# Rotary parts of attention: eight heads at once, through DRAM, content stored once

## The chip, the cores and the metric

One core of a Trainium2 chip runs the kernel. The metric is the device time of one launch in microseconds (us). Five engines work at the same time, each through its own list of instructions: PE (TensorE, matrix products), DVE (VectorE), ACT (ScalarE), POOL (GpSimd) and SP (SyncE, which here only issues DMAs). They meet at semaphores; an instruction that waits holds up all that stands behind it on its engine.

## What is computed

A block of a transformer on x of 2 x 1024 tokens x 128 features: latent attention with 16 heads, then a mixture of 8 experts (top 2). Cut to what matters here:

```python
kv_c = rms(ln(x) @ W_kv) * g_kv                 # 32 latents
q_c = ln(x) @ W_q                               # 64 latents
k_content, q_content = heads(kv_c @ W_kdec, 8), heads(q_c @ W_qdec, 8)
v = heads(kv_c @ W_vdec, 8)
k_rope, q_rope = heads(ln(x) @ W_krope, 32), heads(q_c @ W_qrope, 32)
def rope(y):                                    # y1, y2: the halves of 16
    return y * cos + concat([-y2, y1]) * sin    # the same cos, sin for both halves
q = concat([q_content, rope(q_rope)]); k = concat([k_content, rope(k_rope)])
p = softmax(causal(q @ k.T / sqrt(40)))         # 1024 x 1024 for each of 2 x 16 heads
x = x + (p @ v) @ W_o
x = x + moe(ln(x))                              # router, top 2 of 8, silu(g) * u, down
```

## The kernel before

**Stacks.** Scores are made in single precision out of products of split parts: a key or query y is stored as a high part (fp32r) and a low part, and the contraction runs over the rows [high, low, high] of keys against [high, high, low] of queries. For four heads these rows stand in a stack, one half for keys and one for queries (`ks`, `qs`): rows 0 to 95 are three times 32 rotary features, rows 96 to 119 three times 8 content features (`content`), row 120 a row of ones (keys) or the negative row maximum (queries). Two stacks, `stack0` and `stack1`, take turns. A head's columns are its 1024 tokens.

**Units.** Attention runs in 8 units (u = 0 to 7), each of one batch and four heads. A unit has 8 items s (s = 0 to 3: queries of the first half, c = 0, heads 0 to 3; s = 4 to 7: the second half, c = 1), an item has 6 slots k. In a slot PE makes one or two score tiles (L1428), a chunk for the row maxima of work 13 slots ahead (L1407, `max_chunk`), and products with the values (L1442). ACT takes the exponential, DVE reduces the maxima (L1016, L1021), POOL masks. The chunks of unit u + 1 so begin at slot 35 of unit u (s = 5, k = 5), and there PE waits for the stack of u + 1: for its content (`ld_con`) and for the rotary rows, head by head (`ld_stk`). The negated maximum of each item goes into row 120 of the stack by a DMA (`stack<-mrow`) that ACT issues, and the first score of the item waits for it (L1428).

**Rotary parts before.** For unit u + 1, during unit u: PE projects keys and queries of its four heads (32 features x 4 heads = 128 rows), for each half of the tokens twice, as they are and with the halves swapped (`project`, L1335 for keys; L1338 and L1339 for queries). These 8 products stand in slots given by the table `PRODUCTS`, two in each of s = 0 to 3. DVE multiplies each out of PSUM by cos or sin (`rotate`, L969), POOL adds the pair (L592), ACT copies the high part (L740), POOL subtracts it for the low part (L599). Then SP copies from SBUF into the stack, 32 rows of one head at a time: 24 DMAs of 128 KB a unit (`load_rotary`, L443), each step paced by the scores of the running unit. `content` is computed for all heads ahead of the units and stored in DRAM with the high part twice (6 x 128 rows); a load for a unit takes 24 rows of four heads for keys and as many for queries (L434).

**Ahead of unit 0** PE makes latents and the rotary products of unit 0; DVE makes `rotate` for the keys, then the reciprocal of the key norms (L978), the normed latents (L986), `rotate` for the queries, and the low parts of the content (L993, `content_low`). PE's values (L1387) wait for the first of these (`conl`). SP issues in program order: the rotary rows of the keys, `store_content(0)` and `(1)`, the first head's query rows, `load_content(0)`, the rest of the queries. The first max chunk (L1407) waits for that.

**Other work of SP** beside the units: six fills (`slot_x<-empty`, L499, at s = 0 and 1 of units 1 to 3), stores of the attention result, and, at the end of units 4 and 5, loads for the output projection (`r<-attn`, L512) and the store and load of `mid` (L520).

After attention, the experts run (from 434.4 us on).

## Time and profile before

| | us |
|---|---|
| median of 3 runs (579.42, 585.29, 586.14) | 585.29 |
| time of the profiled execution | 584.87 |
| its span | 583.0 |
| PE busy | 512.4 (88%) |
| DVE busy | 379.9 (65%) |
| ACT busy | 305.7 (52%) |
| POOL busy | 251.6 (43%) |
| DMA q1 | 40384 packets, 60.59 MB, 40.2% of 16 engines' span |

The chain that ended last runs on PE for 63% of the span, on DVE for 14%, through DMAs for 7%, ACT and SP's queue for 4% each. In the trace's times the 8 units begin at 71.4, 113.8, 156.6, 199.8, 242.3, 286.7, 343.8 and 394.2 us; what lies ahead of 71.4 us is called the start here. The profile's PEclk is the granted clock of TensorE as a share of its full 2.4 GHz. In the windows a number in brackets counts instructions.

### The profile page before, as it was taken

To read this page: it belongs to the slowest core of one execution; us is meant where nothing else is said; L and a number is where in the kernel's file an instruction comes from. 1 tells how busy PE (TensorE), PEld (TensorE's weight loads), DVE (VectorE), ACT (ScalarE), POOL (GpSimd) and SP (SyncE) were. 2 spreads that over 40 slices of the span, in tenths; PEclk is the share of its full clock that TensorE was granted. 3 is DMA by queue.
4 is the path that set the end of the run, shared out by engine and by line. 5 is a ranking of instruction groups with operands and counts; after the bars stand their busy time and mean duration, and the time that the engine had idled before them with its cause. 6 is when DMAs were issued, how large, how long until landed. Compare 5 with 4: busy or idle time off the path is not lost.

```text
span 583.0 us, 10164 instructions
## 1 busy us (share of the span) xinstructions
PE 512.4 (88%) x2770; PEld 312.0 (54%) x2770; DVE 379.9 (65%) x1083; ACT 305.7 (52%) x755; POOL 251.6 (43%) x428
## 2 busy tenths in 40 slices
PE   1999789899899899999798699899888868999991
PEld 1556344445445445545445363453442758999990
DVE  7351678678688578778478557887842346555652
ACT  2723146736737636737634743475672444666650
POOL 7343046345255245354245114556620016777441
PEclk9975589999999899999999988999978779999996
DMA  5059925817707807618606520468251001153113
GB/s 170 19 133 293 310 58 136 206 23 173 191 6 172 196 2 179 139 22 193 155 10 153 128 53 3 109 138 327 59 152 40 1 15 37 57 157 123 51 52 121
DMA packets 43446, 66.52 MB, mean 114 GB/s; under 512 B 14912, under 2 KB 27456, under 8 KB 43168
## 3 DMA queue, kind: packets, MB, share of 16 engines
q1 hardware_dynamic: 40384, 60.59, 40.2%
q0 software_dynamic: 2496, 5.15, 2.7%
q8 instruction: 25, 0.41, 0.3%
q14 instruction: 29, 0.24, 0.1%
q10 hardware_dynamic: 512, 0.13, 0.1%
HBM read 26.10 MB, written 16.99 MB: 74 GB/s over the span
## 4 chain that ended last, share of the span: by engine, by line
PE 63%; DVE 14%; DMA 7%; issue 6%; SPq 4%; ACT 4%; POOL 1%; ACTq 0%; DVEq 0%; POOLq 0%
PE bank L1407 12%; PE bank L1442 11%; PE bank L1428 9%; PE bank L1335 5%; PE bank L1647 5%; DVE m L1016 4%; DMA stack<-mrow 3%; DVE bank L1021 3%; PE bank L1639 3%; SPq L443 2%; PE bank L1339 2%; ACT probs L791 2%; PE bank L1626 1%; DMA stack<-content 1%; PE bank L1632 1%
## 5 line engine op out<-in xcount | busy, mean ns | idle before, releaser
L791 ACT ACTIVATE probs<-bank 128x512 f32<-128x512 f32 (+3 forms) x384 | 171.6, 491 | 144.8 <-PE bank L1428 142.3
L1407 PE MATMUL bank<-stack 120*128 120x512 f32 (+2 forms) x384 | 152.3, 406 | 16.7 <-DVE m L1021 8.1
L1428 PE MATMUL bank<-stack 121*128 121x512 f32 (+2 forms) x384 | 153.0, 429 | 7.5 <-DMA stack<-mrow 4.7
L680 POOL TENSOR_SCALAR_AFFINE_SELECT probs<-probs 128x128 f32<-128x128 f32 x256 | 73.6, 300 | 142.7 <-ACT probs L791 140.3
L1407 PEld LDWEIGHTS bank<-stack 120*128 120x128 f32 x384 | 74.9, 196 | 100.7 <-DVE m L1021 40.3
L1016 DVE TENSOR_REDUCE m<-bank 128x1 f32<-128x512 f32 x128 | 88.0, 688 | 20.6 <-PE bank L1407 19.9
L1428 PEld LDWEIGHTS bank<-stack 121*128 121x128 f32 x384 | 72.1, 196 | 53.6 <-ACT probs L791 31.3
L1021 DVE CUSTOM_DVE_ANT_0 bank<-bank,mask 128x128 f32<-128x128 f32 (+3 forms) x128 | 62.4, 506 | 34.7 <-PE bank L1407 33.9
L1442 PE MATMUL bank<-probs,vals 128*9 128x512 f32 (+3 forms) x768 | 83.7, 515 | 0.1
L1021 DVE CUSTOM_DVE_ANT_0 bank<-bank,mask,m 128x128 f32<-128x128 f32 (+3 forms) x128 | 71.0, 555 | 14.8 <-PE bank L1407 6.3
L1261 DVE TENSOR_TENSOR hid<-bank,sg 128x352 f32<-128x352 f32 x46 | 24.1, 523 | 34.9 <-ACT sg L908 33.2
L592 POOL TENSOR_TENSOR t<-t,t 128x512 f32<-128x512 f32 x32 | 40.9, 1279 | 3.7 <-DVE t L969 3.6
L1647 PE MATMUL bank<-dw,hT 128*128 (+1 forms) x276 | 39.8, 282 | 0.8 <-DVE ys L1266 0.7
L1335 PE MATMUL bank<-xnT,wkr 128*128 128x512 f32 x64 | 36.0, 653 | 1.7 <-ACT r L805 1.1
L656 POOL DMA_INDIRECT slot_y<-ys,xs_a x16 | 16.1, 1008 | 48.3 <-DVE ys L1266 45.6
L1647 PEld LDWEIGHTS bank<-dw,hT 128*128 128x128 f32 (+1 forms) x276 | 35.7, 197 | 1.4 <-issue 1.2
L1021 DVE DVE_READ_ACCUMULATOR2_ANT m<- 128x1 f32 x256 | 36.2, 141 | 0.0
L648 POOL DMA_INDIRECT slot_x<-xe,slot_i x32 | 31.3, 978 | 9.8 <-issue 7.3
L908 ACT ACTIVATE sg<-bank 128x352 f32<-128x352 f32 x46 | 21.4, 465 | 26.5 <-PE bank L1631 26.5
L599 POOL TENSOR_TENSOR rot_kl<-t,rot_kh 128x512 fp32r<-128x512 f32 x16 | 20.5, 1282 | 29.4 <-ACT rot_kh L740 29.4
L969 DVE TENSOR_TENSOR t<-bank,cos 128x512 f32<-128x512 f32 x32 | 22.1, 689 | 14.5 <-PE bank L1335 13.9
L656 POOL DMA_INDIRECT slot_y<-ys,xs_c x23 | 23.0, 1002 | 19.3 <-DVE ys L1266 18.1
(173 smaller groups left out, 725.5 us busy)
## 6 DMA issues: line engine op xcount, KB each, us to landing
stack<-rot_kh SPq DMA_DIRECT2D x64, 128.0 KB, 2.4
stack<-rot_qh SPq DMA_DIRECT2D x64, 128.0 KB, 2.4
stack<-content SPq DMA_DIRECT2D x16, 384.0 KB
stack<-rot_kl SPq DMA_DIRECT2D x32, 128.0 KB, 2.4
content<-probs SPq DMA_DIRECT2D x8, 512.0 KB, 5.4
stack<-rot_ql SPq DMA_DIRECT2D x32, 128.0 KB, 2.5
gu_in<-gate_up SPq DMA_DIRECT2D x8, 352.0 KB, 6.0
slot_x<-empty SPq DMA_DIRECT2D x4, 520.0 KB, 4.4
```

Source lines behind the costliest of these rows:

```text
L592: pool.tensor_tensor(out=t1[:, i % 3, :], in0=t1[:, i % 3, :], in1=t2[:, :], op=ALU.add).then_inc(s_ready, 1)
L648: pool.indirect_dma_start(out=xs_d[b][:, :], out_offset=bass.IndirectOffsetOnAxis(ap=slot_i[:, b, n:n + 1], axis=0), in_=xe1[:, k, t, :] i ...
L656: pool.indirect_dma_start(out=yc_d[b][:, :], out_offset=bass.IndirectOffsetOnAxis(ap=xs_tile(n)[:, D:D + 1].bitcast(I32), axis=0), in_=ys[ ...
L680: pool.affine_select(out=tri_p, in_=tri_p, compare_op=ALU.is_ge, fill=0.0, base=0, pattern=[[1, P]], channel_multiplier=-1).then_inc(maske ...
L791: act.activation(probs[c][:, j, p_off(c, kt):p_off(c, kt) + width], ST[(before(c, j) + kt) % len(ST)][:, at:at + width], ACT.Exp, scale=SC ...
L1016: dve.tensor_reduce(m4[:, j, t:t + 1], MX[n % len(MX)][:, :], X, ALU.max).then_inc(mx_read, 1)
L1021: dve.tensor_tensor_reduce(at, at, mask[:, CH - width:CH], 1.0, m4[:, j, t:t + 1] if c else NEG, ALU.add, ALU.max, m4[:, j, t:t + 1]).then ...
L1335: mm = pe.matmul(dst[:, :], wkr[:, k, :], xnT[:, t], start=True, stop=True)
L1407: pe.matmul(MX[n % len(MX)][:, 0:width], qs[p][0:QK, j, q0:q0 + P], ks[p][0:QK, j, k0:k0 + width], start=True, stop=True).then_inc(mx_done, 1)
L1428: pe.matmul(ST[n % len(ST)][:, 0:width], ks[p][0:QK + 1, j, P * kt:P * kt + P], qs[p][0:QK + 1, j, q0:q0 + width], start=True, stop=True). ...
L1442: mm = pe.matmul(PV[32 * j:32 * j + VW, CH - width:CH], vals[:, TB * b + kt, HG * g + j, :], probs[c][:, j, p_off(c, kt):p_off(c, kt) + wi ...
L1647: mm = pe.matmul(YB[:, 0:D], hT[0:IT[i], n % 2, P * i:P * i + P], dw[0:IT[i], bass.ds(e * (3 * D) + D * i, D)], start=(i == 0), stop=(i == 2))
```

## The change

Rotary parts are made for a **pair** of units (eight heads, same batch) at once, and PE makes each feature only once. The 128 rows of a product are now one half (16 features) of eight heads; the other half is the second product of the group. A group n = (pair, keys or queries, half of the tokens) has two products h = 0, 1. DVE multiplies each by cos and by sin out of the same bank (4 `rotate` a group), POOL subtracts and adds, ACT and POOL split as before. So a pair has as many products, `rotate`, sums, copies and lows as one unit had.

The results go to DRAM (`rope`): `store_rope(n, i)` writes the four heads of unit i of the pair, 64 rows x 4 parts x 512 columns = 512 KB. `load_rope(v, a)` reads the keys (a = 0) or queries (a = 1) of a unit in two DMAs: 64 rows of 16 KB (1 MB, high and low) and 32 rows of 16 KB (0.5 MB, the part that the stack holds twice). It waits for the stack's last scores and for the stores. PE's `ld_stk` is now one semaphore for all four heads.

`content` is stored once for each part (4 x 128 rows); a load of a unit takes 16 rows and again 8 rows, for keys and for queries.

The tables `PRODUCTS`, `TURNED` (DVE), `SUMS` and `LOWS` (POOL) and `HIGHS` (ACT) now set the slots: an even unit (0, 2, 4) makes groups 0 to 2 of the next pair (keys of both token halves in s = 0 to 3, queries of the first half in s = 5 to 7), an odd unit (1, 3, 5) makes group 3 (queries of the second half, s = 0 and 1). Units 6 and 7 make none. Ahead of unit 0 all four groups of pair 0 are made; the query groups use `stack1`, then idle, as their place (`rotated`).

```diff
-PRODUCTS = {(q // 2, 3 * (q % 2)): q for q in range(8)}
+PAIRS = UNITS // 2
+GROUPS = 4 * PAIRS
+PRODUCTS = [{(0, 3): (0, 0), (1, 1): (0, 1), (2, 0): (1, 0), (2, 4): (1, 1), (5, 5): (2, 0), (6, 3): (2, 1)},
+            {(0, 2): (3, 0), (0, 5): (3, 1)}]
...
-    con = nc.dram_tensor("content", (6, DH * H, B * T), F32, kind="Internal").ap()
+    con = nc.dram_tensor("content", (4, DH * H, B * T), F32, kind="Internal").ap()
+    rope = nc.dram_tensor("rope", (2 * PAIRS, 2, 4 * HG * (R // 2), T), F32, kind="Internal").ap()
...
+        def rotated(n):
+            return qs[1] if n in (2, 3) else rot
...
-                    high_rows = (con[0:3:2], con[3:5])[a][:, :, CH * i:CH * i + CH].rearrange("k p t -> p k t")
-                    sp.dma_start(high_rows, con_h[a][i % 2].rearrange("p (o t) -> p o t", o=1)
-                                 .to_broadcast([P, 2, CH])).then_inc(con_st[a], 16)
-                    sp.dma_start(con[(1, 5)[a], :, CH * i:CH * i + CH], con_l[a][i % 2]).then_inc(con_st[a], 16)
+                    for x, part in enumerate((con_h, con_l)):
+                        sp.dma_start(con[2 * a + x, :, CH * i:CH * i + CH], part[a][i % 2]).then_inc(con_st[a], 16)
...
+                    both, again = ((3 * R, 3 * R + 2 * DH), (3 * R + DH, 3 * R))[a]
+                    dst = (ks, qs)[a][p]
+                    sp.dma_start(dst[both:both + 2 * DH, :, :].bitcast(F32), rows).then_inc(ld_con[p], 16)
+                    sp.dma_start(dst[again:again + DH, :, :].bitcast(F32), rows[0:DH]).then_inc(ld_con[p], 16)
+            def store_rope(n, i):
+                c, cols = n % NC, slice(CH * (n % NC), CH * (n % NC) + CH)
+                sp.wait_ge(l_ready, 2 * n + 2)
+                sp.dma_start(rope[n // NC, i].rearrange("(x r) t -> r x t", x=4)[:, :, cols],
+                             rotated(n)[64 * i:64 * i + 64, :, cols].bitcast(F32)).then_inc(rope_st[i][c], 16)
+            def load_rope(v, a):
+                m, i = v // 2, v % 2
+                wait(sp, st_done, PER_UNIT * (v - 1))
+                for c in range(NC):
+                    sp.wait_ge(rope_st[i][c], 16 * (2 * m + (2 if i else a + 1)))
+                rows = rope[2 * m + a, i].rearrange("(e j) t -> e j t", j=HG)
+                both, again = ((0, 2 * R), (R, 0))[a]
+                dst = (ks, qs)[a][v % 2]
+                sp.dma_start(dst[both:both + 2 * R, :, :].bitcast(F32), rows).then_inc(ld_stk[v % 2], 16)
+                sp.dma_start(dst[again:again + R, :, :].bitcast(F32), rows[0:R]).then_inc(ld_stk[v % 2], 16)
...
-            for j in range(HG):
-                load_rotary(0, j, 0)
+            store_rope(0, 0)
+            store_rope(1, 0)
             store_content(0)
+            load_rope(0, 0)
             store_content(1)
-            load_rotary(0, 0, 1)
+            store_rope(2, 0)
+            store_rope(3, 0)
+            load_content(0)
+            load_rope(0, 1)
             load_latents(2)
             load_latents(3)
+            for n in range(4):
+                store_rope(n, 1)
...
-                    if s == 2 and not last:
-                        load_content(u + 1)
-                    if s == 4 and u < UNITS - 2:
-                        sp.wait_ge(wk_full, 8 * (u + 2))
-                        load_rot(u + 2)
-                    for h in range(2):
-                        n = 2 * s + h - 5
-                        if 0 <= n < 2 * HG and not last:
-                            wait(sp, st_done, PER_UNIT * u + before(s // HG, s % HG) + h * WORK[s // HG] // 2)
-                            load_rotary(u + 1, n % HG, n // HG)
+                    more = not last and next_pair(u) < PAIRS
+                    n = 4 * next_pair(u)
+                    if not last and u % 2 == 0:
+                        if s < 2:
+                            sp.wait_ge(st_done, PER_UNIT * u + 4 * s + 1)
+                            load_rope(u + 1, s)
+                        if s == 2:
+                            sp.wait_ge(st_done, PER_UNIT * u + 4 * s + 1)
+                            load_content(u + 1)
+                        if s in (3, 5) and more:
+                            for i in range(2):
+                                store_rope(n + s // 2 - 1, i)
+                    if not last and u % 2 == 1:
+                        if s == 0:
+                            load_rope(u + 1, 0)
+                            for i in range(2):
+                                store_rope(n + 2, i)
+                        if s == 1:
+                            load_content(u + 1)
+                        if s == 2:
+                            for i in range(2):
+                                store_rope(n + 3, i)
+                        if s == 3:
+                            load_rope(u + 1, 1)
+                        if s == 4 and u < UNITS - 3:
+                            sp.wait_ge(wk_full, 8 * (next_pair(u) + 1))
+                            load_rot(next_pair(u) + 1)
...
+            rotary(0)
+            rotary(1)
             for i in (2, 3):
                 low_latents(i)
+            rotary(2)
+            rotary(3)
...
-            high(0, 0)
-            high(0, 1)
+            for n in range(2):
+                high(n, 0)
+                high(n, 1)
             content_high(0)
-            high(0, 2)
+            high(2, 0)
+            high(2, 1)
             content_high(1)
-            high(0, 3)
+            high(3, 0)
+            high(3, 1)
...
+            def rotate(n, h, k, src):
+                o, c = 2 * n + k, n % NC
+                dst = t2[:, :] if h else t1[:, o % 3, :]
+                tab_r = (cos, sin)[h ^ k]
+                dve.wait_ge(wk_full, 2 * n + h + 1)
+                if h == 0:
+                    wait(dve, l_ready, o - 2)
                 else:
-                    wait(dve, s_ready, 4 * v + i)
+                    wait(dve, s_ready, o)
                 dve.tensor_tensor(out=dst, in0=src[:, :], in1=tab_r[:, CH * c:CH * c + CH],
                                   op=ALU.mult).then_inc(wk_free, 1)
...
-                pe.wait_ge(wk_free, 5 + i)
+                pe.wait_ge(wk_free, 10 + 2 * i)
...
-                        pe.wait_ge(ld_con[p], 32 * (u // 2 + 1))
-                    pe.wait_ge(ld_stk[p][j], 96 * (u // 2 + 1))
+                        pe.wait_ge(ld_con[p], 64 * (u // 2 + 1))
+                        pe.wait_ge(ld_stk[p], 64 * (u // 2 + 1))
...
+                        if next_pair(u) < PAIRS and (s, k) in PRODUCTS[u % 2]:
+                            g, h = PRODUCTS[u % 2][s, k]
+                            n = 4 * next_pair(u) + g
+                            if (g, h) == (0, 0):
+                                pe.wait_ge(ld_wr, 32 * (next_pair(u) + 1))
                                 wait(pe, att_ok, 2 * (u - 1))
-                                if u == G + 1:
-                                    pe.wait_ge(attT_ok, 2)
-                                if u == FREE:
-                                    pe.wait_ge(x2T_ok, 2)
-                            if q == 4:
-                                pe.wait_ge(wql_ok, u + 2)
-                            if (u, q) == (FREE, 1):
-                                pe.wait_ge(route, 2)
-                            if (u, q) == (FREE, 6):
-                                pe.wait_ge(route, 18)
-                            pe.wait_ge(wk_free, 8 * (u + 1) + q)
-                            project(u + 1, q, WK)
+                            if (g, h) == (2, 0):
+                                pe.wait_ge(wql_ok, next_pair(u) + 1)
+                                wait(pe, att_ok, 2 * u)
+                            if u == G + 1:
+                                pe.wait_ge(attT_ok, 2)
+                            pe.wait_ge(wk_free, 4 * n + 2 * h)
+                            project(n, h, WK)
...
-def partners(w):
-    halves = w.reshape(w.shape[0], H, 2, R // 2)
-    return np.stack([w, halves[:, :, ::-1].reshape(w.shape)], 1)
+def by_half(w):
+    w = w.reshape(w.shape[0], 2, 2, HG, 2, R // 2).transpose(0, 4, 1, 2, 5, 3)
+    return w.reshape(w.shape[0], 2, -1)
```

SP's queue from the latents on to the first loads for unit 1, before (`probs1` holds the content's parts, `rot_kh`, `rot_kl`, `rot_qh`, `rot_ql` the rotary parts; the eight rows of `stack0<-rot_k*` ahead of the first row are left out):

```order
L421 DMA content<-probs1_75 128x2x512
L423 DMA content<-probs1_75 128x512
L443 DMA stack0_56<-rot_qh_60 32x1024 x2
L443 DMA stack0_56<-rot_ql_61 32x1024
L411 DMA qcT_50<-probs0_74 64x512 x2
L402 DMA wkr_66<-w_kr 128x2x128
L403 DMA wqr_67<-w_qr 128x2x128
L434 DMA stack0_56<-content 24x4x1024 x2
L443 DMA stack0_56<-rot_qh_60 32x1024 x2
L443 DMA stack0_56<-rot_ql_61 32x1024
L443 DMA stack0_56<-rot_qh_60 32x1024 x2
L443 DMA stack0_56<-rot_ql_61 32x1024
```

And now (`rot` and `stack1` hold the rotary parts of keys and of queries):

```order
L477 DMA rope<-rot_58 64x4x512 x2
L456 DMA content<-probs1_72 128x512 x4
L489 DMA stack0_56<-rope 64x4096
L490 DMA stack0_56<-rope 32x4096
L456 DMA content<-probs1_72 128x512 x4
L477 DMA rope<-stack1_57 64x4x512 x2
L470 DMA stack0_56<-content 16x4x1024
L471 DMA stack0_56<-content 8x4x1024
L470 DMA stack0_56<-content 16x4x1024
L471 DMA stack0_56<-content 8x4x1024
L489 DMA stack0_56<-rope 64x4096
L490 DMA stack0_56<-rope 32x4096
```

The rotary rows of the keys stood ahead of all content stores, straight from SBUF. Now their load stands behind the first four content stores; `load_content(0)` stands behind all content stores of the batch, and behind two stores of query parts; the queries' load comes last.

SP's queue through unit 1 before, with the loads for unit 2 (the rotary copies go on in the same way, 24 in all, with the loads of weights between them):

```order
L499 DMA slot_x0<-empty 16x8320 x2
L434 DMA stack0_56<-content 24x4x1024 x2
L443 DMA stack0_56<-rot_kh_58 32x1024
L443 DMA stack0_56<-rot_kl_59 32x1024
L443 DMA stack0_56<-rot_kh_58 32x1024 x2
L443 DMA stack0_56<-rot_kl_59 32x1024
```

And now, where the stores of the pair's query groups and the two fills stand between the loads:

```order
L489 DMA stack0_56<-rope 64x4096
L490 DMA stack0_56<-rope 32x4096
L477 DMA rope<-rot_58 64x4x512 x2
L563 DMA slot_x0<-empty 16x8320
L470 DMA stack0_56<-content 16x4x1024
L471 DMA stack0_56<-content 8x4x1024
L470 DMA stack0_56<-content 16x4x1024
L471 DMA stack0_56<-content 8x4x1024
L563 DMA slot_x0<-empty 16x8320
L477 DMA rope<-rot_58 64x4x512 x2
L489 DMA stack0_56<-rope 64x4096
L490 DMA stack0_56<-rope 32x4096
```

The loads of a unit are now few and large. In an odd unit the queries' load stands behind two pairs of stores, two fills and the content; the second pair of stores is of parts made in that same unit.

DVE ahead of unit 0 before, from the first `rotate` to `content_low`, with the semaphores that each waits for:

```order
L969 TENSOR_TENSOR t_62<-bank,cos 128x512 [waits wk_full,ld_tab]
L969 TENSOR_TENSOR t_63<-bank,sin 128x512 [waits wk_full]
L969 TENSOR_TENSOR t_62<-bank,cos 128x512 [waits wk_full]
L969 TENSOR_TENSOR t_63<-bank,sin 128x512 [waits s_ready,wk_full]
L978 RECIPROCAL krs<-krs 128x16 [waits kr_in]
L980 COPY probs_75<-krs 128x512 [waits krd]
L986 TENSOR_TENSOR probs_75<-bank,probs_75 32x512 [waits rbd] x4
L969 TENSOR_TENSOR t_62<-bank,cos 128x512 [waits wk_full]
L969 TENSOR_TENSOR t_63<-bank,sin 128x512 [waits s_ready,wk_full]
L969 TENSOR_TENSOR t_62<-bank,cos 128x512 [waits l_ready,wk_full]
L969 TENSOR_TENSOR t_63<-bank,sin 128x512 [waits s_ready,wk_full]
L993 TENSOR_TENSOR probs_75<-bank,probs_75 128x512 [waits conh] x8
```

And now:

```order
L1045 TENSOR_TENSOR t_59<-bank,cos 128x512 [waits wk_full,ld_tab]
L1045 TENSOR_TENSOR t_59<-bank,sin 128x512 [waits wk_full]
L1045 TENSOR_TENSOR t_60<-bank,sin 128x512 [waits wk_full]
L1045 TENSOR_TENSOR t_60<-bank,cos 128x512 [waits s_ready,wk_full]
L1045 TENSOR_TENSOR t_59<-bank,cos 128x512 [waits wk_full]
L1045 TENSOR_TENSOR t_59<-bank,sin 128x512 [waits l_ready,wk_full]
L1045 TENSOR_TENSOR t_60<-bank,sin 128x512 [waits s_ready,wk_full]
L1045 TENSOR_TENSOR t_60<-bank,cos 128x512 [waits s_ready,wk_full]
L1056 RECIPROCAL krs<-krs 128x16 [waits kr_in]
L1058 COPY probs_72<-krs 128x512 [waits krd]
L1064 TENSOR_TENSOR probs_72<-bank,probs_72 32x512 [waits rbd] x4
L1045 TENSOR_TENSOR t_59<-bank,cos 128x512 [waits l_ready,wk_full]
```

Eight `rotate` instead of four stand ahead of the reciprocal (L978, now L1056), and eight more instead of four ahead of the first `content_low` (L993, now L1071); the last row shown is the first of these, the seven after it read alike. From the fourth on most wait for a sum or a low part of POOL.

## Rows read from the trace of the kernel before

**Rows 1.** windows by unit: stretch, length, PE, PEld, DVE, ACT, POOL, PEclk, DMA, GB/s

```profile
156.60:199.80 43.20, 40.99 (x225) 21.15 (x225) 33.43 (x92) 25.75 (x63) 19.53 (x41) 1.00 0.53 126
...
343.80:394.20 50.40, 46.92 (x248) 23.59 (x246) 40.44 (x125) 26.47 (x65) 23.85 (x45) 0.97 0.40 89
394.20:434.40 40.20, 36.52 (x195) 16.95 (x193) 28.54 (x69) 27.10 (x63) 21.93 (x49) 0.93 0.56 183
```

**Rows 2.** groups of instructions by line: scores, and rotary products of keys

```profile
L1428 PE MATMUL bank<-stack 121*128 121x512 f32 (+2 forms) x384 | 153.0, 429 | 7.5 <-DMA stack<-mrow 4.7 <-ACT probs L791 2.5
...
L1335 PE MATMUL bank<-xnT,wkr 128*128 128x512 f32 x64 | 36.0, 653 | 1.7 <-ACT r L805 1.1 <-ACT r L811 0.5
```

**Rows 3.** chain of work that ended last, 150 to 236 us: start, length, what

```profile
151.96 4.62 DMA stack<-mrow
...
157.35 0.86 PE bank L1335 x2
...
169.35 0.23 PE bank L1338
169.58 0.42 PE bank L1339
```

**Rows 4.** windows of three work items of unit 2 (s = 0, 2, 6)

```profile
156.62:162.82 6.20, 6.20 (x33) 2.85 (x34) 3.94 (x11) 2.12 (x6) 1.99 (x5) 1.00 0.54 118
...
168.72:174.42 5.70, 5.70 (x32) 2.50 (x31) 4.56 (x11) 2.42 (x6) 3.28 (x6) 1.00 0.01 2
...
189.42:194.02 4.60, 4.40 (x27) 2.40 (x25) 3.46 (x15) 4.27 (x12) 1.61 (x5) 1.00 0.90 193
```

**Rows 5.** timeline of POOL ahead of unit 0: start, length, instruction, [idle <-releaser]

```profile
29.37 1.28 POOL L599 TENSOR_TENSOR rot_kl<-t,rot_kh 128x512 fp32r<-128x512 f32 x1 [4.21 <-ACT rot_kh L740]
...
32.61 1.27 POOL L599 TENSOR_TENSOR rot_kl<-t,rot_kh 128x512 fp32r<-128x512 f32 x1 [0.74 <-ACT rot_kh L740]
...
42.10 1.26 POOL L599 TENSOR_TENSOR rot_ql<-t,rot_qh 128x512 fp32r<-128x512 f32 x1 [3.39 <-ACT rot_qh L740]
```

**Rows 6.** timeline of DVE ahead of unit 0

```profile
28.81 0.25 DVE L978 RECIPROCAL krs<-krs 128x16 f32<-128x16 f32 x1 [2.85 <-ACT krs L731]
...
40.06 0.69 DVE L993 TENSOR_TENSOR probs<-bank,probs 128x512 fp32r<-128x512 f32 x1 [0.56 <-ACT probs L749]
```

**Rows 7.** timeline of PE ahead of unit 0

```profile
44.80 7.19 PE L1387 MATMUL bank<-probs,probs 32*128 32x128 f32 x32
...
57.62 2.07 PE L1379 MATMUL bank<-probs 64*128 64x512 f32 x2
62.23 0.76 PE L1407 MATMUL bank<-stack 120*128 120x256 f32 x2 [2.53 <-DMA stack<-content]
```

**Rows 8.** windows of stretches with one kind of transfer

```profile
25.00:25.50 0.50, 0.50 (x7) 0.50 (x6) 0.23 (x1) 0.50 (x2) 0.17 (x1) 1.00 0.81 184
44.00:51.00 7.00, 7.00 (x31) 6.21 (x30) 0.91 (x2) 2.91 (x5) 4.28 (x4) 0.50 1.04 381
189.00:192.00 3.00, 3.00 (x17) 1.92 (x13) 2.74 (x10) 2.43 (x6) 0.53 (x2) 1.00 0.98 216
199.50:204.00 4.50, 4.23 (x15) 1.65 (x15) 1.76 (x5) 1.24 (x3) 0.59 (x2) 0.62 0.71 159
395.50:404.00 8.50, 7.56 (x48) 2.90 (x48) 5.52 (x15) 4.91 (x12) 4.31 (x13) 1.00 0.98 340
```

**Rows 9.** timeline of the SP queue at the end of units 4 and 5

```profile
282.62 0.33 SPq L512 DMA_DIRECT2D r<-attn  x1
...
329.73 0.62 SPq L520 DMA_DIRECT2D mid<-xe  x1
```

**Rows 10.** timeline of PE at the end of unit 4

```profile
282.22 0.66 PE L1459 MATMUL bank<-ident,r 128*128 128x128 f32 x4 [0.46 <-DMA r<-attn]
...
286.27 0.63 PE L1459 MATMUL bank<-ident,r 128*128 128x128 f32 x4 [1.65 <-issue]
```

**Rows 11.** who waited for whom over the whole span: us, times, longest

```profile
DVE xe L1059 <- DMA mid<-xe: 4.9, 1, 4.9
```

More of the change, by code:

```diff
@@ L973, in _ @@
             dve.wait_ge(ld_tab, 32)
-            for q in range(4):
-                rotate(0, q, bank[q % 4])
+            for n in range(2):
+                for h in range(2):
+                    for k in range(2):
+                        rotate(n, h, k, bank[2 * n + h])
             dve.wait_ge(kr_in, 1)
@@ L1233, in _ @@
                             row_max(u + 1 if nxt else u, m, i)
-                        q = PRODUCTS.get((s, k))
-                        if q is not None and not last:
-                            rotate(u + 1, q, WK)
+                        if next_pair(u) < PAIRS and (s, k) in TURNED[u % 2]:
+                            g, h, t = TURNED[u % 2][s, k]
+                            rotate(4 * next_pair(u) + g, h, t, WK)
                         if k == 3 and s in (4, 5) and u > 0:
```

178 lines of the change are left out of this document (87 added, 91 removed), and 3 rows, old and new, of the table TURNED.

## Prediction, made before the changed kernel ran

> **What bounds the kernel now.** The windows by unit come first: in unit 2, free of disturbances, PE is busy 40.99 of 43.20 us, DVE 33.43, ACT 25.75, POOL 19.53; unit 7, which makes no rotary parts, takes 40.20 [rows 1]. So PE sets the pace of attention. Item windows show where: PE is busy all of s = 0 and of s = 2 (5.70 of 5.70 us beside 4.56 of DVE), but in s = 6 PE has 4.40 of 4.60 and ACT 4.27 [rows 4]. A rotary product costs PE time in the first half; in the second, an ACT copy costs as well. The chain gives the prices: a key product 0.86 us, a query product 0.23 + 0.42 [rows 3].
>
> Beside that there are stalls by transfers. Scores waited 4.7 us in all for `mrow` rows [rows 2]; one such row took 4.62 us to land, behind a fill [rows 3]. In the start, first max chunk at 62.23, after a wait for content [rows 7]: nothing hides there, so every us of the start is a us of the kernel.
>
> **The sum**, against the profiled execution's 584.87 (0.42 below the median).
>
> *Start: +27.* First DVE and POOL. Lows of POOL follow each other at 3.24 us (29.37, 32.61) [rows 5]: a sum, ACT's copy, a low. Now there are four rounds, each from two products into the one `t2`. The first sum waits for a third product (0.69), so sums end at about 29.4, 32.6, 35.8; the eighth `rotate` follows that and the reciprocal moves from 28.81 [rows 6] to 36.5: +7.7. The query products move along, and with them POOL's first query low, which stands behind ACT's first content copies, from 42.10 [rows 5] to 49.8. The next low follows at 53.0, the third query sum ends at 55.6, the last `rotate` at 56.3. Behind it waits `content_low`, at 56.4 where it was at 40.06 [rows 6]. PE's values wait for that: 57.1, then 7.2 us of values and four content products of 2.07 [rows 7], so PE is free at 72.6.
>
> Then the DMAs, one after another by bandwidth. Rates in rows 8: 381 GB/s (stores of 128 rows), 340 (loads of 128 rows), 216 (SBUF copies of 32 rows), 159 (the content load of 24 rows). No row shows a load of 64 long rows from DRAM; the bounds are 159 and 340, so 9.9 and 4.6 us for the 1.5 MB of keys or queries. I take 216, that is 7.0, since the rows that land are of that count; a 64-row copy ran at 184 GB/s with a share of 0.81, about the same for a full one. A store of 512 KB is then 2.4 us (bounds 1.5 to 3.3). The content load is 4.9 us at 159; in four pieces it is between 4.9 and 9.8 (each piece as slow as a whole), I take 6. `content_low` is done at 57.9, stores are issued at 59: 1 MB, 2.7 (61.7), keys 7 (68.7), 1 MB 2.7 (71.4), two query stores 4.8 (76.2), content 6 (82.2), queries 7: 89.2. So +27, and the DMAs, not PE, end last. The first `mrow` lands amid four stores more: +1.
>
> The Trainium skill, page SBUF — State Buffer, section "Door 1: The DMA port swizzle", says that partitions 0 to 63 reach no more DMA ports than 0 to 31, so that a 64-row transfer is no faster than one of 32. The trace agrees (184 GB/s at 0.81 against 216 at 0.98 [rows 8]); by it the 1 MB key load stays near 216, and long rows buy nothing there. The page DMA: Bandwidth & Descriptors, section "Bandwidth", tells the reverse of size: transfers of 1 MB or more get three quarters of the peak (measured with 128 partitions); by that a load would take 4.6 us, which is the last rival.
>
> *Units: PE.* A pair has the 12 matmuls of one unit's keys and queries (4 x 0.86 + 4 x 0.65 = 6.04 us). Odd units keep 1.3 of 6.04, all in s = 0: 4.74 us less; DVE's 4.56 of 5.70 [rows 4] comes close behind, so I count 3.8, three times: -11.4. Even units save 2.6 in the first half; the query group in s = 5 to 7 adds 1.3 of PE and two ACT copies of 0.63 where both are nearly full (s = 6), together about 2.6: 0. Bounds: -1.3 to +2 each. Unit 6 loses all products: 46.92 PE of 50.40 [rows 1], -6.
>
> *Units: stalls.* Behind a fill the `mrow` of a unit's start was late; the fills move behind loads and stores: -4.7 [rows 2], and the stretch at clock 0.62 after the third (199.5 to 204 [rows 8], 4.5 x 0.38 = 1.7): -6 in all. At the end of unit 4 SP issued the second `r<-attn` at 282.62, behind rotary copies [rows 9]; PE lost 0.46 and 1.65 us there [rows 10]; I add 2 for a lower clock behind that, an estimate by the 1.7 above. Those copies are gone: -4. The `mid` store stood behind query copies, issued at 329.73 [rows 9], and DVE waited 4.9 us for its load [rows 11]: -5.
>
> *Units: new waits.* In units 1 and 3 SP's order is keys 7, two stores 4.8, a fill (520 KB, about 1.4), content 6, a fill 1.4, two stores 4.8, queries 7: 32.4 us after the unit's start, with no gap. PE wants the whole stack at slot 35 of 48, the last of s = 5: in unit 2 s = 6 began 32.8 us in [rows 4], so about 32, and 28.4 where the unit is 3.8 shorter. So PE waits some 4 us in each: +8. In unit 0 the four stores and two contents left over from the start stand ahead of the loads: +3. Unit 5 has no stores, and even units carry 20 us of loads: 0. What waits behind PE then is everything, as max chunks and scores share its queue.
>
> Sum: 584.9 + 27 + 1 - 11.4 - 6 - 6 - 4 - 5 + 8 + 3 = 591.5. Against the median, 0.4 more: **592**.
>
> **Rivals.** The line between same and other is about 2% of 585.29, which is what a measurement of this kernel tells apart: 573.6 and 597.0.
>
> 1. *As worked out*: 592, with its own range 582 to 597. For it: PE and DMA rows. Against it: four terms rest on the 216 GB/s.
> 2. *Slower: loads of 64 long rows run as the content load, 159 GB/s.* 1.5 MB take 9.9: two in the start (+5.8) and two in each of units 1 and 3 (+11.6): 609. It decides where 1.5 MB take more than 7.8 us (six of them on the path, 5 us from 592 to 597), 192 GB/s. For it: the nearest load from DRAM into a stack is that row. Against it: it had 24 rows, not 64.
> 3. *Slower: freed PE time is not had.* DVE with 33.43 of 43.20 in unit 2 and ACT in the second half bind when PE is lighter; odd units then gain 2 and unit 6 3 instead of 3.8 and 6: 592 + 5.4 + 3 = 600. For it: unit 7 has no rotary parts and still takes 40.20 [rows 1]; that is 3 below unit 2, not 6. Against it: unit 7 carries other work.
> 4. *Faster: large loads get 340 GB/s.* Keys and queries 4.6 each, stores 1.5, content 2.3: the start is 4.8 + 1.8 + 3.7 shorter, +17; no waits in units 0, 1, 3 (-11): 592 - 10 - 11 = 571. PE's own 72.6 is a floor for the start, +10. For it: 128-row loads do it [rows 8]. Against it: they use all rows.
>
> **Numbers.** Chances: the first 0.52, the second 0.27, the third 0.08, the fourth 0.13. The range takes in most of 2 and part of 4: 575 to 609. Faster by over 2%: 0.12 (nearly all of the fourth); slower: 0.36 (the second, the third, and a little of the first); within: 0.52.
>
> **What would show it.** `content_low` near 56 and the first max chunk near 89, ended by the query load; a 1.5 MB load of 7 us; odd units near 39 us in PE terms but with a wait of some 4 us for `stack<-rope` at slot 35 of units 1 and 3; unit 6 near 44; no `mrow` wait above 2 us; the waits for `r<-attn` and `mid` gone. The prediction is wrong if DMAs of different rows overlap, so that the start ends with PE at 73, or if SP's queue, waiting for a store, holds a load back longer than the bandwidth says.

## The result, and the profile after

The changed kernel takes 620.5 us (median of 4 runs, 614.6 to 628.7) where the kernel before took 583.9 in the same session. Some executions ran slower at a lower TensorE clock; times from here on are medians of the others and ratios compare those (for after 615.9, of two runs, against about 580), and since the profiled execution of the kernel before, 584.9 us, was one of the slower ones, its stages below are in all nearly 5 us too long. The ratio is 1.062, 95% interval 1.055 to 1.069: slower, and outside the range on record. The profiled execution of after has a span of 615.2 us, 32.2 above the 583.0 of before.

Four windows split that span at the first max chunk, the first score and the end of attention (columns as in [rows 1]). First the kernel before:

```profile
0.00:62.20 62.20, 46.88 (x152) 26.14 (x153) 27.05 (x77) 23.56 (x44) 26.95 (x28) 0.79 0.56 158
62.20:71.40 9.20, 7.38 (x15) 3.78 (x16) 6.62 (x26) 0.53 (x2) 0.00 (x0) 0.50 1.01 347
71.40:434.40 363.00, 335.07 (x1742) 172.73 (x1742) 273.14 (x765) 212.82 (x510) 162.57 (x336) 0.96 0.49 120
434.40:583.00 148.60, 123.03 (x866) 109.34 (x862) 73.14 (x215) 68.77 (x200) 62.09 (x65) 0.89 0.21 67
```

And after:

```profile
0.00:90.50 90.50, 46.13 (x153) 26.36 (x153) 32.06 (x85) 25.33 (x47) 36.33 (x35) 0.69 0.53 131
90.50:102.30 11.80, 7.17 (x15) 3.68 (x16) 6.62 (x26) 0.84 (x3) 0.72 (x1) 0.50 0.90 317
102.30:465.70 363.40, 320.08 (x1678) 167.94 (x1678) 267.99 (x757) 209.13 (x502) 150.82 (x324) 0.94 0.61 150
465.70:615.20 149.50, 124.01 (x866) 111.75 (x862) 73.16 (x215) 68.77 (x200) 62.20 (x65) 0.88 0.21 67
```

The way to the first score is 102.3 us instead of 71.4: +30.9, where the sum had +28. The eight units take 363.4 us instead of 363.0, where the sum had about 21 less. What follows attention is 0.9 longer. So the start has nearly the length that was forecast; what is missing is the gain in the units. PE did lose work there: 335.1 us busy before, 320.1 after, 15 less, at a granted clock of 0.94 instead of 0.96. It stood idle for 15.4 us more.

The groups of instructions by line show who kept it waiting; the score line answers to [rows 2]:

```profile
L1488 PE MATMUL bank<-stack 120*128 120x512 f32 (+2 forms) x384 | 158.5, 420 | 37.8 <-DMA stack<-rope 19.2 <-DVE m L1101 10.5 <-DVE m L1096 4.1
L1509 PE MATMUL bank<-stack 121*128 121x512 f32 (+2 forms) x384 | 147.3, 414 | 20.8 <-DMA stack<-mrow 18.4 <-ACT probs L866 2.1
```

Scores (now L1509) waited 18.4 us for `mrow` rows, where they waited 4.7 before and the sum had none left. The 19.2 us at L1488 are all in one wait, the end of the start: no unit waited for `stack<-rope` at slot 35. Of the 18.4 us, 14.2 stand at one place of the units, the first score of s = 4, in unit 0 for example:

```profile
128.04 1.22 PE L1509 MATMUL bank<-stack 121*128 121x512 f32 x2 [3.50 <-DMA stack<-mrow]
```

The same from the view of waits (us in total, times, longest):

```profile
ACT wqh L789 <- DMA wqr<-w_qr: 25.3, 1, 25.3
...
PE bank L1488 <- DMA stack<-rope: 19.2, 1, 19.2
PE bank L1509 <- DMA stack<-mrow: 18.4, 13, 3.5
...
DVE xe L1139 <- DMA mid<-xe: 2.2, 1, 2.2
```

The start, in the timelines of PE and DVE (these answer to [rows 6, 7]):

```profile
56.41 7.19 PE L1468 MATMUL bank<-probs,probs 32*128 32x128 f32 x32 [4.38 <-DVE probs L1071]
...
69.24 2.07 PE L1460 MATMUL bank<-probs 64*128 64x512 f32 x2
90.49 0.77 PE L1488 MATMUL bank<-stack 120*128 120x256 f32 x2 [19.18 <-DMA stack<-rope]
...
99.66 0.37 PE L1496 MATMUL bank<-ident,m 128*4 128x128 f32 x1 [2.73 <-ACT mrow L846]
...
102.31 0.77 PE L1509 MATMUL bank<-stack 121*128 121x512 f32 x1 [0.66 <-DMA stack<-mrow]
```

```profile
35.04 0.24 DVE L1056 RECIPROCAL krs<-krs 128x16 f32<-128x16 f32 x1
...
55.68 2.47 DVE L1071 TENSOR_TENSOR probs<-bank,probs 128x512 fp32r<-128x512 f32 x4
```

The reciprocal begins at 35.04 (worked out: 36.5), the first `content_low` at 55.68 (56.4), PE ends its content products at 71.3 (72.6), the first max chunk is at 90.49 (89.2), and a query load ends the wait. Behind it, PE lost 2.73 us that the sum did not have, because ACT was late with the row maxima. ACT stood 25.3 us at the weights of the next pair (`wqr<-w_qr`), whose load SP had put behind four stores, and the first copy of a maximum is queued behind that instruction.

### The profile page after: what moved, and what is told of

It reads as the page before. It is cut to its first block, busy times and chain, and to the rows that moved or that the text cites. A ratio compares the mean times of both kernels' runs of the same rounds, so it can differ in the third digit from the quotient of the medians.

```text
span 615.2 us, 9848 instructions
## 1 busy us (share of the span) xinstructions
PE 497.4 (81%) x2706; PEld 309.7 (50%) x2706; DVE 379.8 (62%) x1083; ACT 304.1 (49%) x751; POOL 250.1 (41%) x424
## 4 chain that ended last, share of the span: by engine, by line
PE 51%; DMA 22%; DVE 10%; ACT 6%; issue 5%; SPq 2%; POOL 2%; ACTq 1%; DVEq 0%; POOLq 0%
DMA stack<-mrow 16%; PE bank L1509 9%; PE bank L1488 8%; PE bank L1523 8%; PE bank L1723 5%; PE bank L1715 3%; DMA wqr<-w_qr 2%; ACT probs L866 2%; DVE bank L1101 2%; DMA rope<-stack 2%; DVE m L1096 2%; PE bank L1702 1%; PE bank L1414 1%; PE bank L1532 1%; PE bank L1703 1%
## 5 line engine op out<-in xcount | busy, mean ns | idle before, releaser
L1488 PE MATMUL bank<-stack 120*128 120x512 f32 (+2 forms) x384 | 158.5, 420 | 37.8 <-DMA stack<-rope 19.2
L1509 PE MATMUL bank<-stack 121*128 121x512 f32 (+2 forms) x384 | 147.3, 414 | 20.8 <-DMA stack<-mrow 18.4
L752 POOL TENSOR_SCALAR_AFFINE_SELECT probs<-probs 128x128 f32<-128x128 f32 x256 | 74.4, 302 | 173.3 <-ACT probs L866 168.9
L1488 PEld LDWEIGHTS bank<-stack 120*128 120x128 f32 x384 | 76.9, 201 | 121.0 <-DVE m L1101 52.0
L1509 PEld LDWEIGHTS bank<-stack 121*128 121x128 f32 x384 | 74.1, 201 | 60.7 <-ACT probs L866 25.3
L1101 DVE CUSTOM_DVE_ANT_0 bank<-bank,mask 128x128 f32<-128x128 f32 (+3 forms) x128 | 62.4, 505 | 45.1 <-PE bank L1488 44.4
L1523 PE MATMUL bank<-probs,vals 128*9 128x512 f32 (+3 forms) x768 | 80.9, 499 | 1.7 <-ACT oT L874 1.4
L664 POOL TENSOR_TENSOR rot<-t,rot 128x512 fp32r<-128x512 f32 x28 | 35.8, 1279 | 6.1 <-ACT rot L812 6.1
L726 POOL DMA_INDIRECT slot_y<-ys,xs_a x16 | 16.2, 1011 | 49.1 <-DVE ys L1346 46.7
L1045 DVE TENSOR_TENSOR t<-bank,cos 128x512 f32<-128x512 f32 x32 | 21.9, 689 | 15.4 <-POOL t L657 9.0
L1045 DVE TENSOR_TENSOR t<-bank,sin 128x512 f32<-128x512 f32 x32 | 21.8, 687 | 9.8 <-POOL rot L664 3.8
```

What stands on the lines that cost most here:

```text
L664: pool.tensor_tensor(out=rotated(n)[:, 2 + h, cols], in0=t1[:, o % 3, :], in1=rotated(n)[:, h, cols].bitcast(F32), op=ALU.subtract).then_i ...
L726: pool.indirect_dma_start(out=yc_d[b][:, :], out_offset=bass.IndirectOffsetOnAxis(ap=xs_tile(n)[:, D:D + 1].bitcast(I32), axis=0), in_=ys[ ...
L752: pool.affine_select(out=tri_p, in_=tri_p, compare_op=ALU.is_ge, fill=0.0, base=0, pattern=[[1, P]], channel_multiplier=-1).then_inc(maske ...
L1045: dve.tensor_tensor(out=dst, in0=src[:, :], in1=tab_r[:, CH * c:CH * c + CH], op=ALU.mult).then_inc(wk_free, 1)
L1101: dve.tensor_tensor_reduce(at, at, mask[:, CH - width:CH], 1.0, m4[:, j, t:t + 1] if c else NEG, ALU.add, ALU.max, m4[:, j, t:t + 1]).then ...
L1488: pe.matmul(MX[n % len(MX)][:, 0:width], qs[p][0:QK, j, q0:q0 + P], ks[p][0:QK, j, k0:k0 + width], start=True, stop=True).then_inc(mx_done, 1)
```

## What the transfers of after look like

Three windows in unit 0, each with one kind of load for unit 1 (columns as in [rows 8]): the key load, the 1 MB of the query load, the content load.

```profile
104.00:111.80 7.80, 6.71 (x21) 3.57 (x20) 6.79 (x17) 4.18 (x11) 2.64 (x7) 0.87 1.02 225
112.20:114.80 2.60, 1.86 (x7) 0.91 (x7) 2.36 (x6) 1.65 (x3) 1.97 (x4) 1.00 1.05 392
116.50:122.00 5.50, 4.28 (x13) 2.05 (x13) 5.12 (x12) 2.39 (x6) 3.19 (x7) 1.00 1.09 109
```

The key load to rows 0 to 63 and 64 to 95 runs at 225 GB/s, near the 216 of the sum. The query load to rows 32 to 95 runs at 392. The content load, in pieces of 16 and 8 rows, moves 109 GB/s while the share of the DMA engines is 1.09, as full as in the two other windows. And the chain that ended last shows what stands behind these loads (start, length, what):

```profile
116.00 11.99 DMA stack<-mrow
...
149.39 7.65 DMA stack<-mrow
...
163.57 7.94 DMA stack<-mrow
```

A row of 2 KB takes up to 12 us from its issue to the score that waits for it. The longest is the row of s = 4, issued at 116.00 right behind the queries' and the content's load; it ends at the 128.04 above.

## Experiments

Theory A, formed from these rows: a `mrow` row waits for what the DMA engines already have (their backlog), and the pieces of 8 rows make that long. Rival B: it is the rows of 16 KB of the rope loads, since a fill, whose rows are long too, delayed a row before ([rows 3]). Rival C: the engines are simply fuller, whatever the order. A separate question is what ends the start. The kernel before took 580.2 to 581.9 us beside these runs; ratios are to it.

| run | us | ratio (95%) |
|---|---|---|
| e1_start | 614.3 | 1.059 (1.048 to 1.069) |
| e2_rows4k | 617.6 | 1.065 (1.052 to 1.078) |
| e3_paced | 599.5 | 1.034 (1.025 to 1.043) |
| e4_con24 | 597.7 | 1.030 (1.022 to 1.039) |
| e5_content_only | 585.0 | 1.005 (1.001 to 1.009) |
| e6_start_con24 | 595.3 | 1.020 (1.014 to 1.027) |
| e7_all | 585.3 | 1.010 (1.006 to 1.013) |
| e8_all_late | 586.2 | 1.006 (1.002 to 1.010) |
| e9_no8 | 601.9 | 1.034 (1.025 to 1.042) |
| e10_rows32 | 587.0 | 1.006 (1.002 to 1.011) |
| e11_split | 602.8 | 1.035 (1.028 to 1.042) |
| e12_low_early | 578.7 | 0.998 (0.995 to 1.001) |

### What holds the rows up

**e2_rows4k**, rope loads by head:

```diff
-                sp.dma_start(dst[both:both + 2 * R, :, :].bitcast(F32), rows)
-                sp.dma_start(dst[again:again + R, :, :].bitcast(F32), rows[0:R])
+                for j in range(HG):
+                    sp.dma_start(dst[both:both + 2 * R, j, :].bitcast(F32), rows[:, j, :])
+                    sp.dma_start(dst[again:again + R, j, :].bitcast(F32), rows[0:R, j, :])
```

> Same loads of rope at the same places, but one DMA for each head, so rows of 4 KB in place of 16 KB; nothing is paced. Theory 'backlog' (a small mrow transfer waits for all bytes issued ahead of it, however they are cut): scores wait for mrow 18 us in all as before, within 4; time 615 to 621. Rival 'long rows' (mrow waits behind packets of 16 KB that take over 1 us each): waits fall to 8 us or less, time 600 to 607.

```profile
L1510 PE MATMUL bank<-stack 121*128 121x512 f32 (+2 forms) x384 | 148.8, 418 | 16.8 <-DMA stack<-mrow 14.1 <-ACT probs L867 2.3
```

Rows of 4 KB leave 14.1 us of waits, just at the edge of what theory A expected, and the time as it was: rival B does not explain the loss. But "however they are cut" is not true either. By the packets of the queue that carries them, the first two rows issued in each of units 1 to 6 landed 4.8 to 7.9 us after their issue in after and 2.5 to 4.5 here, so long rows do hold up a small transfer; PE hardly waits for these two. The row of s = 4 in these units, issued behind the content load, took 7.3 to 9.8 us in after and still 7.4 to 9.4 here; 12.7 of the 14.1 us are at the first score of s = 4.

**e3_paced**, the same pieces, each behind scores of the running unit:

```diff
+                    for h in range(2):
+                        wait(sp, st_done, PER_UNIT * u + before(s // HG, s % HG) + h * WORK[s // HG] // 2)
+                        if s < 2:
+                            load_rope(u + 1, 0, 2 * s + h)
+                        if s == 2:
+                            load_content(u + 1, h)
+                        if s in (3, 4):
+                            load_rope(u + 1, 1, 2 * (s - 3) + h)
```

> The same cut by heads, and each head's load (384 KB), each half of the content load and each store of rope waits for the scores of the running unit, one piece in half an item. Theory 'backlog': a row waits for one piece only, the mrow waits of scores fall from 18.4 to about 5 us, and the units give back most of what was forecast of them: 598 to 604. Rival 'the engines are simply too full' (total bytes): waits stay above 12 us or turn into waits for stack<-rope at slot 35, time above 612.

```profile
L1507 PE MATMUL bank<-stack 121*128 121x512 f32 (+2 forms) x384 | 142.8, 402 | 4.4 <-ACT probs L864 2.3 <-DMA stack<-mrow 1.8
```

The same bytes in the same cut as in e2_rows4k, but in steps: 1.8 us of waits for rows, and 18 us less time. Rival C falls: the engines have the time, it is what they still hold at the moment when a row is issued.

**e4_con24** takes back the content edit alone (six stored parts, loads of 24 rows by the lines of the kernel before):

```diff
-                    sp.dma_start(dst[both:both + 2 * DH, :, :].bitcast(F32), rows).then_inc(ld_con[p], 16)
-                    sp.dma_start(dst[again:again + DH, :, :].bitcast(F32), rows[0:DH]).then_inc(ld_con[p], 16)
+                    sp.dma_start((ks, qs)[a][p][3 * R:QK, :, :].bitcast(F32),
+                                 src[:, g * HG:g * HG + HG, :]).then_inc(ld_con[p], 16)
```

> Content is stored as in the kernel before (six parts, the high part twice) and loaded in one DMA of 24 rows for keys and one for queries, in place of pieces of 16 and 8 rows; all else as changed. Theory 'pieces of 8 rows are slow': the content load of a unit takes 5 us instead of 8, the start ends 2 to 3 us earlier (first max chunk at 88), mrow waits fall by some us; time 611 to 615. Rival: stores of half as much again cost what the loads gain; 617 to 621.

```profile
L1508 PE MATMUL bank<-stack 121*128 121x512 f32 (+2 forms) x384 | 141.4, 397 | 7.9 <-DMA stack<-mrow 5.4 <-ACT probs L865 2.3
```

In the window on its content load in unit 0:

```profile
118.00:121.00 3.00, 2.43 (x7) 1.16 (x7) 2.71 (x8) 0.66 (x2) 1.96 (x4) 1.00 0.81 170
```

170 GB/s with a share of 0.81 instead of 109 with 1.09, waits of 5.4 us, none of them at s = 4, and the time 18 us lower, far below the 611 to 615 expected; the start did not move (first max chunk at 90.37). The whole gain is in the units:

```profile
103.40:446.00 342.60, 311.71 (x1677) 160.24 (x1677) 268.07 (x757) 208.20 (x502) 150.13 (x324) 0.98 0.60 160
```

They take 342.6 us, 20.8 less than in after and about what the prediction had promised. The waits for rows are 13.0 of that. PE's busy time for the same work is 8.4 us less too, at a granted clock of 0.98 where after had 0.94, so the waits are not the whole of the gain.

**e9_no8** leaves out only the 8-row pieces, for units 2 to 7, so that those rows of the stack keep what an earlier unit had there:

```diff
-                    sp.dma_start(dst[again:again + DH, :, :].bitcast(F32), rows[0:DH]).then_inc(ld_con[p], 16)
+                    if v < 2:
+                        sp.dma_start(dst[again:again + DH, :, :].bitcast(F32), rows[0:DH]).then_inc(ld_con[p], 16)
```

> The changed kernel without the pieces of 8 rows in the content loads of units 2 to 7 (the pieces of 16 rows stay; what the 8 rows hold is then stale, so a third of the content product is wrong there). Theory 'the 8-row pieces hold the DMA engines and the mrow rows behind them': units 1 to 6 get as short as in e4_con24, 14 us less than in the changed kernel, time 602 to 607, mrow waits of scores below 9 us. Rival 'any piece of content there, 16 rows too': time 612 to 619.

```profile
L1510 PE MATMUL bank<-stack 121*128 121x512 f32 (+2 forms) x384 | 143.1, 401 | 8.3 <-DMA stack<-mrow 5.6 <-ACT probs L867 2.2
```

Waits 5.6 us, time 601.9. Units 1 to 6 have the lengths of e4_con24 within half a us each (40.3, 43.4, 41.8, 44.9, 47.2, 41.5 against 40.8, 43.4, 41.9, 44.9, 47.3, 41.5); unit 0, whose load still has the pieces, has 46.7 against 42.6. So it takes the pieces of 8 rows to hold up the `mrow` rows; those of 16 rows alone don't. That e9_no8 moves fewer bytes is not the reason, since e4_con24 moves all of them. Whether it is their few rows, or only that they are more DMAs, these runs don't part.

**e5_content_only**, the content edit on the kernel before.

> The kernel before with the content edit alone: content stored once in four parts, loaded in pieces of 16 and 8 rows; rotary parts as before. Theory 'the 8-row pieces hold up the DMA engines by themselves': content takes some 8 us instead of 5, mrow rows queue behind it, scores wait 8 us or more for them; 586 to 596. Rival 'they only hurt beside the long loads': within 2 us of the kernel before, 579 to 583.

```profile
L1429 PE MATMUL bank<-stack 121*128 121x512 f32 (+2 forms) x384 | 154.7, 434 | 5.1 <-DMA stack<-mrow 2.9 <-ACT probs L792 1.9
```

The time, 585.0, lies between the two ranges, 0.5% above before by the ratio; the waits, 2.9 us where before had 4.7, are on the rival's side. Among small copies that SP paces, the 8-row pieces cost little; behind 1.5 MB issued at once the cut costs 18 us. It takes both, which is why either e3_paced or e4_con24 removes most of it.

### What ends the start

**e1_start**: the key load goes ahead of the content stores, and the next pair's weights ahead of the content load.

```diff
             store_rope(1, 0)
+            load_rope(0, 0)
             store_content(0)
-            load_rope(0, 0)
...
             store_rope(3, 0)
+            sp.wait_ge(wk_full, 8)
+            load_rot(1)
             load_content(0)
```

> Only the order of SP's queue ahead of unit 0: the key load (1.5 MB) stands ahead of the content stores, and the weights for the next pair (load_rot) ahead of the content load. Theory 'the start is a chain of transfers one after another': the key load takes 7 us out of the chain and the content copies of ACT no longer hold up the row maxima, so the first max chunk moves from 90.5 to about 83 us, the first score from 102.3 to about 92, time about 610. Rival 'the start ends with PE, DVE and POOL': no row moves by more than 2 us, time 617 to 620.

The key load now runs alone, at 46 to 53 us, at the same 225 GB/s; yet the first max chunk is at 91.10:

```profile
46.00:53.00 7.00, 6.82 (x12) 1.93 (x11) 2.77 (x5) 1.71 (x3) 3.50 (x3) 0.80 1.03 225
```

```profile
91.10 0.77 PE L1488 MATMUL bank<-stack 120*128 120x256 f32 x2 [18.29 <-DMA stack<-rope]
```

So what the order gave was used up behind it. SP issued the queries' load at 70.6 instead of 74.5, but the first max chunk came 20.5 us after that instead of 16.0; from 70 to 91 us the DMA engines have a share of 1.01 at 162 GB/s. That the content pieces do this is what e6 tests. Only ACT's wait went (first score 101.5).

**e6_start_con24**: this order and the 24-row content.

> The start's order of e1_start together with the 24-row content of e4_con24. Theory 'the start is a chain of transfers, and in e1_start the 8-row pieces used up what the order gave': the first max chunk moves to 82 to 84 us, the first score to 92 to 95, time 587 to 591. Rival 'something other than the transfers holds the start at 90': first max chunk at 89 to 91, time 595 to 598.

```profile
86.33 0.77 PE L1487 MATMUL bank<-stack 120*128 120x256 f32 x2 [15.09 <-DMA stack<-rope]
...
95.76 0.77 PE L1508 MATMUL bank<-stack 121*128 121x512 f32 x1 [1.15 <-DMA stack<-mrow]
...
110.36 0.79 PE L1508 MATMUL bank<-stack 121*128 121x512 f32 x1 [3.56 <-DMA stack<-mrow]
```

First max chunk at 86.33, 4.8 us earlier than in e1_start, so the content pieces had used up most of the 7; 4 us earlier than in e4_con24, less than the 6 to 8 expected; first score at 95.76, 7.6 us earlier. Only 2.4 us of it reached the time, and the range of 587 to 591 was missed: unit 0 now takes 47.3 us instead of 42.6, and in it the score at 110.36 waits 3.56 us for a row, while stores left over from the start and the loads for unit 1 are under way.

**e7_all** adds the pacing of e3_paced and a semaphore for each head (`ld_stk[p][j]`, as before the change). **e8_all_late** is e7_all with 3.5 MB of the start's stores issued in steps of unit 0.

> The start's order, the 24-row content, loads of rope cut by heads and paced as in e3_paced, and a semaphore for each head again, so that PE waits for one head's rows and not for all four. If backlog and the start's transfers are all that the change lost: first max chunk near 77 us, first score near 87, units as in e4_con24 or a us less each; 574 to 582, against 581 before. Rival 'pacing and 24 rows remove the same waits and the start is bound by PE and POOL': 586 to 591.

> e7_all, and the stores of the start that unit 0 does not need (the second unit's rotary parts, content of the second batch) are issued in steps during unit 0. Theory 'the first mrow rows wait behind 4 MB of stores': first score 9 us behind the first max chunk instead of 10 to 12, time 2 to 4 us below e7_all. Rival: the stores come back as mrow waits inside unit 0, no difference within 1 us.

```profile
81.36 0.77 PE L1485 MATMUL bank<-stack 120*128 120x256 f32 x2 [10.14 <-DMA stack<-rope]
...
93.86 0.77 PE L1506 MATMUL bank<-stack 121*128 121x512 f32 x1 [4.16 <-DMA stack<-mrow]
```

```profile
81.32 0.76 PE L1494 MATMUL bank<-stack 120*128 120x256 f32 x2 [10.05 <-DMA stack<-rope]
...
90.33 0.77 PE L1515 MATMUL bank<-stack 121*128 121x512 f32 x1 [0.66 <-DMA stack<-mrow]
```

PE begins at 81.4 (77 was expected), 5 us earlier than in e6_start_con24, since it needs one head and not four. In e7_all the first score then waits 4.16 us for its row; in e8_all_late that wait is gone, but unit 0 is 3.1 us longer, and the two times are the same. e7_all's target was missed by 3 us, e8_all_late's rival was right.

**e10_rows32**: the 1 MB of keys to rows 32 to 95, like the queries.

> e8_all_late with the long key loads put on rows 32 to 95 of the stack, as the long query loads are, and the short piece on rows 0 to 31 (the queries' low part is stored first, so that the same products are formed). Theory 'rows 0 to 63 share half of the ports': a window on the key load of the start shows over 300 GB/s instead of 225 and the load ends 2 us earlier; in the units less backlog, time 0 to 3 us below e8_all_late. Rival 'it is the key load's place in the queue, not its rows': the rate stays at 225 GB/s and the time within 1 us.

The key load in e8_all_late and in e10_rows32:

```profile
46.00:51.00 5.00, 5.00 (x8) 1.39 (x7) 1.71 (x3) 1.71 (x3) 2.38 (x3) 0.69 0.96 237
```

```profile
46.00:51.00 5.00, 5.00 (x8) 1.29 (x6) 1.75 (x3) 1.71 (x3) 2.21 (x3) 0.65 0.98 252
```

237 against 252 GB/s, not over 300, and no gain in time. In these loads by heads the 0.5 MB to 32 rows stand between the long pieces, so this does not settle what the rows are worth.

**e11_split**: even units make both key groups, odd units both query groups.

> e10_rows32 with the groups shared evenly: even units make the two key groups, odd units the two query groups (in s = 0 to 2). Theory of the prediction 'a query group in s = 5 to 7 costs 2.6 us, in the first half 1 to 1.3': units 0, 2 and 4 get 2 to 3 us shorter, units 1, 3 and 5 about 1 longer, time 3 to 5 below e10_rows32, at the kernel before or a little under it (577 to 582). Rival: PE has the time in either place, no difference within 1 us.

```profile
178.79 0.58 PE L1524 MATMUL bank<-stack 121*128 121x256 f32 x1 [5.86 <-ACT probs L881]
```

```profile
ACT wqh L804 <- DMA wqr<-w_qr: 12.4, 3, 6.2
```

A miss by my own order: the weights' load came behind the query loads, ACT stood 12.4 us at it, at most 6.2 at a time, and PE 5.86 us behind ACT. Beside that, units 2 and 4 are 2.5 and 1.7 us shorter than in e8_all_late, and unit 1, less that wait, some 4 longer (48.9 against 39.1). So what the groups cost in one place they cost about as much in the other.

**e12_low_early**: e8_all_late with `content_low(0)` and `(1)` among the query products on DVE.

```diff
                     for k in range(2):
+                        if (n, h, k) in ((3, 0, 0), (3, 1, 1)):
+                            content_low(n - 3 + h)
                         rotate(n, h, k, bank[2 * (n - 2) + h])
-            for i in range(4):
+            for i in (2, 3):
```

> e8_all_late with the low parts of the content's first two chunks placed between the query products of DVE in the start (ahead of the third group's end, where DVE waits for POOL anyway). Theory 'what is left of the start is a chain of transfers that begins with the first content store': that store moves from 57 to about 51 us, values and content products of PE end at 67 instead of 71, first max chunk at 75 to 77 instead of 81, time 4 to 6 us below e8_all_late: 579 to 583, level with the kernel before. Rival 'the query parts of POOL, done at 60, hold the start': the first max chunk stays at 80 to 82, time 585 to 587.

```profile
52.18 7.32 PE L1476 MATMUL bank<-probs,probs 32*128 32x128 f32 x32
...
65.14 2.07 PE L1468 MATMUL bank<-probs 64*128 64x512 f32 x2
74.43 0.77 PE L1496 MATMUL bank<-stack 120*128 120x256 f32 x2 [7.22 <-DMA stack<-rope]
...
83.64 0.77 PE L1517 MATMUL bank<-stack 121*128 121x512 f32 x1 [0.87 <-DMA stack<-mrow]
```

```profile
L1517 PE MATMUL bank<-stack 121*128 121x512 f32 (+2 forms) x384 | 142.5, 399 | 5.7 <-ACT probs L872 2.6 <-DMA stack<-mrow 2.6
```

Values at 52.2 us (56.4 in after), first max chunk at 74.4, first score at 83.6, 6.7 us earlier than in e8_all_late; the time is 7.5 us lower, just under the 579 to 583 expected. What was left of the start was a chain that begins where DVE's `content_low` stands. With it the pair-wise rotary parts are level with the kernel before (0.998, interval 0.995 to 1.001): 37 us below the change as made, from the order of SP's and DVE's lists, the cut of the loads, the heads' semaphores and the content.

## Point by point

- **Start, +28: its length was near, +30.9, and partly by luck.** DVE's and POOL's rounds at 3.24 us, the place of `content_low`, the end of the key load: each within 1.5 us. But SP could issue the queries' load at 74.5, where the stores of the sum ended at 76.2, and from there content and queries took 16.0 us to the first max chunk, where the sum had 13.0. Nor do such transfers simply add up: with the key load's 7 us out of the chain the first max chunk did not come earlier (e1_start). The 2.7 us of ACT at the weights were not seen: I counted the stores that SP issues ahead of the load, not who waits for it.
- **Units, stalls, -6: this is the step that failed.** It took the 4.7 us of waits for `mrow` away and put nothing in their place ("no `mrow` wait above 2 us"). "The fills move behind loads and stores" is true, but the rows then stand behind those loads: 18.4 us of waits, 14.2 of them for the row of s = 4, which is issued right behind the content load. The term behind it is the content load: I gave it a bound (4.9 to 9.8 us) for its bandwidth alone and let its lateness count only for the loads behind it in SP's queue.
- **Units, new waits, +8 and +3: the transfer was right, PE was not.** The view of waits has no PE wait for `stack<-rope` at slot 35 of any unit. The query load of unit 1 landed at 181.8, 32.4 us after the unit's start, as forecast; but PE, late by the rows, began slot 35 only 32.5 us after the start (at 181.88, 0.63 us idle ahead of it), in unit 3 after 36.1, not 28.4. The lateness had been paid ahead of slot 35.
- **Units, PE, -11.4, 0 and -6: near once the rows are out of the way.** In e4_con24 units 1 and 3 are 2.0 and 0.6 shorter than before, in e12_low_early 3.8 and 2.9, where the sum had 3.8 each; unit 2 is within 0.3 in both; unit 6 is 8.9 shorter, more than the 6.
- **`r<-attn` and `mid`, -9: the waits went, the sum was too large.** No wait for `r<-attn` is left in after; the one for `mid` is 2.2 us (view of waits above) where it was 4.9 [rows 11], not none. Unit 5 is 5.7 us shorter (51.45 against 57.16), 9.9 in e4_con24, with the 3.8 of PE in it; unit 4, where the 4 us for `r<-attn` were counted, is not shorter (44.9 in e4_con24, 44.4 before).
- **Rival 2** gave 609 for slow loads of 64 rows. The side was right, the mechanism was not: the long loads ran at 225 and 392 GB/s. Rival 3, that freed PE time is not had, falls by e12_low_early. Of rival 4, the rate was seen for the queries' 1 MB alone.
- **A rule weighed in one place only.** Of the Trainium skill, SBUF — State Buffer, "Door 1: The DMA port swizzle", the trace of after agrees twice: the key load stayed at 225 GB/s though its rows are long, and the loads of queries, whose 64 rows cross row 64, ran at 392. With the keys there too, e10_rows32 showed only 252. The same section of the Trainium skill counts ports by groups of four partitions, by which 8 rows reach fewer than 16 or 24; the 109 GB/s at a share of 1.09, against 170 at 0.81 for 24 rows, are in line with that. I had used the rule for the long loads and not for the pieces of 8 rows.

## What to carry to other kernels

A tiny transfer that the critical path waits for can be late by what the DMA engines still hold at its issue: here a 2 KB row landed 1.3 us after its issue with idle engines and up to 10.8 behind a content load. When copies are gathered into large DMAs, ask first what small ones are issued next to them, and spread the large ones over the work. How a load is cut matters as well: the same content cut into 16 and 8 rows ran at 109 GB/s with the engines full, in 24 rows at 170 with room left, and whatever is queued behind pays the difference. Where a start hides nothing, the place of one instruction in an engine's list can count: moving two `content_low` brought the first max chunk 6.9 us earlier, more than the order of the transfers (4.0) or the heads' semaphores (5.0).
